# Pairwise bilinear interactions in f32: the first two quads as tiles of eight nodes by 16 features, part of the adds by accumulating transfers, a third of the own tiles multiplied by GpSimd

### What does this kernel compute?

```python
# r_inputs: (2048, 40, 64) f32; param: (64, 780, 64) f32; 780 = pairs (i, j) with i < j of 40 nodes
p = inputs[:, rowidx]
q = inputs[:, colidx]
out = jnp.einsum('bie,fie,bif->bi', p, param, q)
return out[:, None, :]
```

### What was edited?

The two folded quads 0 and 1 become one set of eight nodes for the 16 moving pairs that lie past them: a fold4 tile has four slots, each with 16 features of all eight nodes. VectorE writes the four products of 128 x 2 x 512 f32 to `front` (two) and `back` (two). GpSimd issues a transfer of 1 MB from SBUF to SBUF that adds `back` onto `front`, goes on with its other work, and eight slots later adds the two halves of `front` into `low`. The number of slots stays 780; the tiles of a chunk fall from 105 to 89, the groups of sums from 105 to 89. Of the 60 own tiles, 20 are copied from PSUM by ScalarE to `spill` and multiplied there by GpSimd. Sums are taken in the order in which tiles become ready; a store takes the 16 rows that are used of each of the four quarters. The rings of buffers change as the constants show.

```diff
-MOVING = 14
-MULT = 13
-LOW = 14
+MOVING = 12
+MULT = 9
+LOW = 12
 HIGH = 4
+QUAD = 2
 TILES = 4
 LAG = 10
+LATE = 9
+FINAL = 8
 OWN = 4
 WARM = 4
-OUTS = 4
+OUTS = 2
+FOLD2_QUADS = [0] + list(range(2, NQ - 1))
 def chunk_tiles():
-    folds = [("fold", 2 * q + a, m) for q in range(1, NQ) for m in range(q) for a in range(2)]
+    fold2 = [("fold2", 2 * q + a, m) for q in range(1, NQ) for m in range(q) for a in range(2) if m > 1 or q == 1]
+    fold4 = [("fold4", a, 0) for a in range(4, N // 2)]
     own = [("own", d, k) for d in range(NQ // 2) for k in range(3)]
     out = []
-    for i, tile in enumerate(folds):
+    for i, tile in enumerate(fold2):
         out.append(tile)
-        if i % 6 == 5 and len(own) > 2:
+        if fold4 and i >= 1 + (16 - len(fold4)) * 50 // 16:
+            out.append(fold4.pop(0))
...
+        if len(own) > 2 and i >= 3 + (15 - len(own)) * 11 // 3:
             out.append(own.pop(0))
...
+KIND = [t[0] for _, t in ALL]
+NSLOT = [{"own": 1, "fold2": 2, "fold4": 4}[kind] for kind in KIND]
 FIRST_SLOT = [sum(NSLOT[:j]) for j in range(len(ALL) + 1)]
-FOLDS = [sum(n == 2 for n in NSLOT[:j]) for j in range(len(ALL) + 1)]
+LAST_SLOT = [FIRST_SLOT[j + 1] - 1 for j in range(len(ALL))]
...
+SPILLED = [j for j, (_, (kind, _, k)) in enumerate(ALL) if kind == "own" and k == 0]
+SPILLED_SLOTS = [FIRST_SLOT[j] for j in SPILLED]
+SPILLS = [sum(i < j for i in SPILLED) for j in range(len(ALL) + 1)]
+BY_DVE = [v - sum(s < v for s in SPILLED_SLOTS) for v in range(FIRST_SLOT[-1] + 1)]
+READY = [LAST_SLOT[j] + (LATE if KIND[j] == "fold4" else 0) for j in range(len(ALL))]
+SUM_ORDER = sorted(range(len(ALL)), key=lambda j: READY[j])
+PLACE = [SUM_ORDER.index(j) for j in range(len(ALL))]
...
+    for v in range(FIRST_SLOT[-1]):
+        out.append(("slot", v))
+        if g < NGROUPS and v >= READY[SUM_ORDER[g * TILES + TILES - 1]] + LAG:
             out.append(("sums", g))
             g += 1
...
+    if kind == "fold4":
+        return [(r, 2 * a + u) for r in range(8)]
+    if kind == "fold2":
...
+        oct8 = sb("oct8", [P, 4, CH])
...
+        front = sb("front", [P, QUAD, 2, 2, CH])
+        back = sb("back", [P, QUAD, 2, 2, CH])
+        spill = sb("spill", [P, 2, CH])
...
+        def low_of(j):
+            return low[:, PLACE[j] % LOW, :, :]
+        def sums_before_low(j):
+            return (PLACE[j] - LOW) // TILES + 1 if PLACE[j] >= LOW else 0
...
+            def wait_summands(tiles):
+                pe.wait_ge(prod_ready, max(BY_DVE[LAST_SLOT[j] + 1] for j in tiles))
+                for j in tiles:
+                    if j in SPILLED:
+                        pe.wait_ge(spill_prod_ready, SPILLS[j] + 1)
+                folds = [j for j in tiles if KIND[j] == "fold2"]
+                if folds:
+                    pe.wait_ge(fold2_ready, FOLD2[max(folds)] + 1)
+                folds = [j for j in tiles if KIND[j] == "fold4"]
+                if folds:
+                    pe.wait_ge(fold4_ready, FOLD4[max(folds)] + 1)
...
+                tiles = SUM_ORDER[g * TILES:(g + 1) * TILES]
                 wait_position_free(SUMS_AT[g])
+                if g == 0:
+                    pe.wait_ge(pick8_ready, 2)
                 if g < NGROUPS - 1:
-                    pe.wait_ge(prod_ready, FIRST_SLOT[end])
-                    pe.wait_ge(fold_ready, FOLDS[end])
-                for j in range(first, end):
+                    wait_summands(tiles)
+                for i, j in enumerate(tiles):
                     if g == NGROUPS - 1:
-                        pe.wait_ge(prod_ready, FIRST_SLOT[j + 1])
-                        pe.wait_ge(fold_ready, FOLDS[j + 1])
-                    s = (j - first) // 2
-                    pick = pick4 if NSLOT[j] == 2 else pick2
+                        wait_summands([j])
+                    s = i // 2
+                    pick = {"fold4": pick8, "fold2": pick4, "own": pick2}[KIND[j]]
                     for u in range(2):
-                        q = 2 * (j % 2) + u
-                        mm = pe.matmul(ps_sums(g)[32 * q:32 * q + 32, :], pick[:, 32 - 4 * s:64 - 4 * s], low[:, j % LOW, u, :],
+                        q = 2 * (i % 2) + u
+                        mm = pe.matmul(ps_sums(g)[32 * q:32 * q + 32, :], pick[:, 32 - 8 * s:64 - 8 * s], low_of(j)[:, u, :],
                                        start=s == 0, stop=s == TILES // 2 - 1)
...
+                if kind == "own" and j not in SPILLED:
                     n = own_no(ch, a, b)
                     dve.wait_ge(own_ready[n % OWN], 16 * (n // OWN + 1))
-                    product(v, low[:, j % LOW, :, :], xo[:, n % OWN, :, :])
-                else:
-                    n = mult_no(ch, b)
+                    wait_low_free(j)
+                    product(v, low_of(j), xo[:, n % OWN, :, :])
...
+                elif kind == "fold4":
+                    i = FOLD4[j]
+                    dve.wait_ge(oct_ready, 16 * (ch + 1))
+                    if i >= QUAD:
+                        dve.wait_ge(fold4_ready, i - QUAD + 1)
+                    for k in range(2):
+                        product(v + k, front[:, i % QUAD, k, :, :], twice(oct8[:, k, :]))
+                    if i >= QUAD:
+                        dve.wait_ge(back_added[i % QUAD], 16 * (i // QUAD))
+                    for k in range(2):
+                        product(v + 2 + k, back[:, i % QUAD, k, :, :], twice(oct8[:, 2 + k, :]))
...
+            def add_sums(j):
+                i = FOLD4[j]
+                pool.wait_ge(back_added[i % QUAD], 16 * (i // QUAD + 1))
+                wait_low_free(j)
+                pool.tensor_tensor(low_of(j), front[:, i % QUAD, 0, :, :], front[:, i % QUAD, 1, :, :],
+                                   ALU.add).then_inc(fold4_ready, 1)
+            waiting = []
+            for j, (ch, (kind, a, b)) in enumerate(ALL):
+                while waiting and LAST_SLOT[j] >= LAST_SLOT[waiting[0]] + FINAL:
+                    add_sums(waiting.pop(0))
+                if j in SPILLED:
+                    n = own_no(ch, a, b)
+                    pool.wait_ge(own_ready[n % OWN], 16 * (n // OWN + 1))
+                    pool.wait_ge(spill_ready, SPILLS[j] + 1)
+                    wait_low_free(j)
+                    pool.tensor_tensor(low_of(j), spill[:, :, :], xo[:, n % OWN, :, :],
+                                       ALU.mult).then_inc(spill_prod_ready, 1)
+                elif kind == "fold2":
+                    pool.wait_ge(prod_ready, BY_DVE[LAST_SLOT[j] + 1])
+                    pool.tensor_tensor(low_of(j), low_of(j), high[:, FOLD2[j] % HIGH, :, :],
+                                       ALU.add).then_inc(fold2_ready, 1)
+                elif kind == "fold4":
+                    i = FOLD4[j]
+                    pool.wait_ge(prod_ready, BY_DVE[LAST_SLOT[j] + 1])
+                    pool.dma_start(front[:, i % QUAD, :, :, :], back[:, i % QUAD, :, :, :],
+                                   accum_op=ALU.add).then_inc(back_added[i % QUAD], 16)
+                    waiting.append(j)
...
+            def spill_slot(i):
+                act.wait_ge(t_ready, SPILLED_SLOTS[i] + 1)
+                if i >= 1:
+                    act.wait_ge(spill_prod_ready, i)
+                act.activation(spill[:, :, :], ps_slot(SPILLED_SLOTS[i]), ACT.Copy).then_inc(spill_ready, 1)
+            def out_sums(g):
+                act.wait_ge(sums_done, g + 1)
+                if g >= OUTS:
+                    act.wait_ge(stored[g % OUTS], 64 * (g // OUTS))
+                act.activation(o_blk[:, g % OUTS, :], ps_sums(g), ACT.Copy).then_inc(sums_out, 1)
+                act.wait_ge(sums_out, g + 1)
+                for q in range(4):
+                    act.dma_start(out[g, q], o_blk[32 * q:32 * q + 16, g % OUTS, :]).then_inc(stored[g % OUTS], 16)
...
+            for what, i in ORDER:
+                if what == "sums":
+                    out_sums(i)
+                elif i in SPILLED_SLOTS:
+                    spill_slot(SPILLED_SLOTS.index(i))
...
+            def load_oct(ch):
+                if ch:
+                    end = tile_no(ch - 1, ("fold4", N // 2 - 1, 0))
+                    sp.wait_ge(prod_ready, BY_DVE[LAST_SLOT[end] + 1])
+                sp.dma_start(oct8[:, :, :], xo8[ch]).then_inc(oct_ready, 16)
```

More of the change, by code:

```diff
@@ L30 @@
 WSLOTS = 6
-MOVING = 14
-MULT = 13
-LOW = 14
+MOVING = 12
+MULT = 9
+LOW = 12
 HIGH = 4
+QUAD = 2
 TILES = 4
 LAG = 10
+LATE = 9
+FINAL = 8
 OWN = 4
 WARM = 4
-OUTS = 4
+OUTS = 2
+FOLD2_QUADS = [0] + list(range(2, NQ - 1))
 def chunk_tiles():
-    folds = [("fold", 2 * q + a, m) for q in range(1, NQ) for m in range(q) for a in range(2)]
+    fold2 = [("fold2", 2 * q + a, m) for q in range(1, NQ) for m in range(q) for a in range(2) if m > 1 or q == 1]
+    fold4 = [("fold4", a, 0) for a in range(4, N // 2)]
     own = [("own", d, k) for d in range(NQ // 2) for k in range(3)]
     out = []
-    for i, tile in enumerate(folds):
+    for i, tile in enumerate(fold2):
         out.append(tile)
```

(148 more changed lines are left out.)

1 line of the change is left out of this document (removed).

### Where does the old version spend its time?

One profiled execution on the slowest core, in us unless ns is written; L12 is line 12 of the kernel. 1 busy time (PEld: TensorE's weight loads), 2 busy tenths in 40 slices (PEclk: granted clock), 3 DMA queues, 4 the chain that ended last, 5 costly groups with the idle time before them and its releaser, 6 DMA issues.

```text
span 906.7 us, 12548 instructions
## 1 busy us (share of the span) xinstructions
PE 901.4 (99%) x4808; PEld 336.3 (37%) x4808; DVE 886.8 (98%) x789; ACT 64.0 (7%) x106; POOL 839.9 (93%) x364
## 2 busy tenths in 40 slices
PE   9999999999999999999999999999999999999998
PEld 3333333333333333333333333333333333333332
DVE  7999999999999999999999999999999999999997
ACT  0000000000000000000000000000000000000001
POOL 5999999999899999999989999999999999999997
PEclk9999999999999999999999999999999999999999
DMA  9544444366644543536664344343665444535321
GB/s 354 190 165 161 152 140 165 126 218 210 211 166 137 185 141 124 178 116 210 222 203 167 128 178 157 128 163 116 244 214 182 174 140 163 178 113 186 105 97 47
DMA packets 63275, 150.78 MB, mean 166 GB/s; under 512 B 7024, under 2 KB 7280, under 8 KB 63216
## 3 DMA queue, kind: packets, MB, share of 16 engines
q1 hardware_dynamic: 47808, 121.92, 39.4%
q10 hardware_dynamic: 15408, 28.06, 8.4%
HBM read 122.42 MB, written 27.53 MB: 165 GB/s over the span
## 4 chain that ended last, share of the span: by engine, by line
PE 96%; POOL 3%; DVE 0%; POOLq 0%; issue 0%; ACT 0%; DVEq 0%
PE ps L196 75%; PE ps L214 21%; POOL low L290 3%; PE ps L224 0%; POOLq L119 0%; DVE low L263 0%; DVE high L263 0%; ACT o_blk L301 0%; DVE zeros L245 0%; DVEq L262 0%
## 5 line engine op out<-in xcount | busy, mean ns | idle before, releaser
L290 POOL TENSOR_TENSOR low<-low,high 128x1024 f32<-128x1024 f32 x360 | 839.7, 2373 | 61.0 <-DVE high L263 59.8
L196 PE MATMUL ps<-moving,wT 64*128 64x512 f32 x3120 | 707.4, 599 | 0.5
L263 DVE TENSOR_TENSOR low<-ps,mult 128x1024 f32<-128x1024 f32 x360 | 437.9, 1216 | 10.1 <-PE ps L196 10.0
L196 PEld LDWEIGHTS ps<-moving,wT 64*128 64x128 f32 x3120 | 289.5, 186 | 419.2 <-issue 277.3
L263 DVE TENSOR_TENSOR high<-ps,mult 128x1024 f32<-128x1024 f32 x360 | 437.4, 1215 | 0.0
L214 PE MATMUL ps<-low,pick 128*32 128x512 f32 x1680 | 202.8, 598 | 0.4 <-POOL low L290 0.3
L301 ACT ACTIVATE o_blk<-ps 128x512 f32<-128x512 f32 x105 | 62.7, 597 | 838.2 <-PE ps L214 838.2
L214 PEld LDWEIGHTS ps<-low,pick 128*32 128x32 f32 x1680 | 44.3, 109 | 145.3 <-DVE low L263 71.7
L263 DVE TENSOR_TENSOR low<-ps,xo 128x1024 f32<-128x1024 f32 x60 | 72.7, 1217 | 2.5 <-PE ps L196 2.5
L224 PE MATMUL ps<-zeros 128*128 128x256 f32 x8 | 3.8, 654 | 1.1 <-DVE zeros L245 1.1
L224 PEld LDWEIGHTS ps<-zeros 128*128 128x128 f32 x8 | 2.5, 330 | 1.6 <-DVE zeros L245 1.1
## 6 DMA issues: line engine op xcount, KB each, us to landing
wT<-w SPq DMA_DIRECT2D x155, 320.0 KB, 2.9
xo<-xd SPq DMA_DIRECT2D x60, 512.0 KB, 4.0
out<-o_blk ACTq DMA_DIRECT2D x105, 256.0 KB, 2.0
moving<-xv SPq DMA_DIRECT2D x79, 256.0 KB, 4.7
mult<-xm SPq DMA_DIRECT2D x35, 512.0 KB, 4.5
moving<-xv ACTq DMA_DIRECT2D x1, 256.0 KB, 3.4
mult<-xm SPq DMA_DIRECT2D x1, 256.0 KB, 4.0
mult<-xm ACTq DMA_DIRECT2D x1, 256.0 KB, 4.3
```

The costliest lines, as they stand in the source:

```text
L196: mm = pe.matmul(ps_slot(v)[:, u, :], wT[rows, v // GROUP % WSLOTS, v % GROUP * P:v % GROUP * P + P], moving_of(ch, pairs[u])[rows, :], st ...
L263: dve.tensor_tensor(to, ps_slot(v), by, ALU.mult).then_inc(prod_ready, 1)
L290: pool.tensor_tensor(low[:, j % LOW, :, :], low[:, j % LOW, :, :], high[:, FOLDS[j] % HIGH, :, :], ALU.add).then_inc(fold_ready, 1)
```

### What were the times without the change?

| | |
|---|---|
| median of 3 runs | 908.36 us (907.53 to 908.66) |
| profiled execution, its own time | 908.52 us |
| its span in the profile | 906.7 us |
| TensorE busy | 901.4 us (99%) |
| VectorE busy | 886.8 us (98%) |
| GpSimd busy | 839.9 us (93%) |
| ScalarE busy | 64.0 us (7%) |
| DMA | 150.78 MB, mean 166 GB/s |

### What happened to the run time?

Change in run time: +1.4%.

The kernel became slower: 919.54 us (median of 4 runs, 917.53 to 927.26) against 908.41 before, ratio 1.014 (95% interval 1.0104 to 1.0175). The forecast was 886 us. The profiled execution took 917.73 us, its span is 916.0 us.

What follows compares the result with a forecast made beforehand. VectorE was taken to stay the bound, with 760 products of 1.13 us (859 us); 908.4 less 22.6 us for 20 products moved off it gave 885.8, forecast as 886 us, range 876 to 904.

Steps and rivals of the forecast that it cites:

- Step 1: On GpSimd: 316 adds and multiplies take 749 us; 64 transfer issues, about 1 us each, fit the 110 us of room.
- The prediction's case for slower: On GpSimd: adding transfers land after 11 us, it stands about 2 us longer in 64 periods, about 1,010 us; slower 0.22.
- Step 2: On the 1 MB transfers: issue about 1 us, plain landing about 7 us; no term for delaying other transfers.
- Step 3: On VectorE: 20 products fewer save 22.6 us; 16 fewer groups of sums, 31 us, only keep TensorE below VectorE.
- Step 4: At the kernel's start and end: head and tail stay, so no time is added or saved there.

### Why was the prediction wrong?

The prediction said 886 us: 20 products off VectorE, 1.13 us each, 22.6 us saved, with VectorE still the bound and the transfers fitting into GpSimd's spare time. Measured were 919.54 us, 11.1 us slower than before.

**The main cause: the accumulating transfers, 64 of 1 MB.** The prediction gave them no time beyond their issue on GpSimd. With each cut to 64 KB and everything else kept, the kernel took 896.65 us, so the transferred bytes cost 22.9 us. They took 37.7% of the time of all 16 DMA engines. Adding is a large part of it: with a plain copy of the same bytes, which took 19.8% and landed after 5.7 us in place of 8.9, the kernel took 900.21 us. That is 2.78 against 5.40 us of all engines per transfer, a factor of 1.94. The Trainium skill, "Collectives: The Full Stack", section "The bandwidth ceiling: the fold count and why AG ≠ RS ≠ AR", says that a reducing transfer is slower than a copying one because it needs two source reads, and gives a measured ratio of 1.93 for collectives. The factor in this case's traces, from SBUF to SBUF, agrees; that the two reads are the reason, no run here shows.

**Step 1, "there is room for 110 us" on GpSimd.** The issue cost was estimated well, 1 us against 0.90 measured. The step that failed is counting GpSimd's room as a total. GpSimd works in order: it comes back for a transfer eight slots later and stands if it has not landed. It stood 36.2 us in 20 of the 64 cases, for up to 4.2 us, and its adds then freed VectorE's buffers late. With the same 1 MB transfers but no wait for the landing the kernel took 904.79 us: 14.8 of the 22.9 us are this wait. VectorE's waits fell from 36 to 25 us there, and the time from its last product to the end from 12.2 to 9.5 us. The prediction's case for slower named this mechanism, but put a landing at 11 us and a loss in each of the 64 periods (1,010 us); it lands after 8.9 us at the median, 7.0 to 13.6, and loses in a third of them.

**Step 2, what the transfers do to others, was left out.** The DMA engines went from 48% to 81% filled, and a 320 KB load of weights landed after 6.7 us in place of 2.9. The other 8.1 us, between 904.79 and 896.65, are with the transfers present and nobody on GpSimd waiting for them. In the one traced execution without GpSimd's wait, TensorE stood 7.4 us for ScalarE's copies of the 20 slots that were taken from VectorE (0.7 us with 64 KB): ScalarE can have four stores to issue before such a copy, and its store issues took 0.63 us each on average in place of 0.44. TensorE stood 0.9 us for moving loads. In the change as made the two were 6.0 and 5.4 us, and TensorE's granted clock fell, to 0.57 and 0.50, after a gap of either kind. How the 8.1 us divide over all executions was not isolated by a run. The split of each store into four and the smaller rings of buffers, which came with the change, were not undone either.

**Step 3, the 22.6 us counted in full, since dropping 16 groups of sums "keeps TensorE below VectorE".** In total it does. TensorE's own pace, where nothing holds it, is 0.86 us for a slot and 1.85 us for a group of sums, so 780 x 0.86 + 89 x 1.85 = 835 us, against 859 us for VectorE's 760 products. (The prediction's 0.9 and 1.93 us would give 874, but also 905 for the kernel before against VectorE's 881; they contain waiting and overlap.) What failed is again the counting of room as a total. Four slots or groups of sums are in flight, so behind a group of sums VectorE has at most three slots ahead, 3.4 us; if one of them is a taken slot, it has two, 2.3 us, while 1.85 us pass for the group and another 1.2 us until VectorE can start on the next slot. Three slots just cover this, two do not. With transfers of 64 KB every later gap of VectorE over 0.06 us lies close behind a group of sums, and the taken slots earned 6.4 us (903.06 without, 896.65 with them), not 22.6. When TensorE's sums were halved as well, 15.3 us more came back (881.38 us) and VectorE's gaps closed. A longer ring, which would test this without leaving sums out, was not run.

**Step 4, "Head and tail stay".** The tail did not: from VectorE's last product to the end it was 6.1 us before, 9.4 us with transfers of 64 KB and 12.2 us in the change as made.

The 16 dropped groups, which the prediction gave no gain of their own, are the likely source of the 4.6 us by which the kernel with small transfers and no taken slots (903.06 us) beat the one before (907.66): VectorE's waits fell from 12.5 to 6.6 us. New rings and stores differ there too, so this is argued and not shown.

**The two parts hurt each other.** With no slots taken, the 1 MB transfers cost 7.6 us (910.64 against 903.06): GpSimd stood even longer for landings, 59 us, but had 746 us of work and a VectorE that asked for less. The taken slots brought GpSimd 20 multiplies of 2.47 us, left VectorE less to do between GpSimd's adds, and put ScalarE's line of stores on the path; with the whole transfers they cost 8.9 us. That these three are what makes the difference is read from the waits; no run parts them.

In sum: 907.7 before, -4.6 for the new tiles with small transfers, -6.4 for the taken slots, +22.9 for the bytes of the 1 MB transfers beside them, 919.5 us.

### What carries over to other kernels?

When an engine at its limit is relieved, a comparison of totals is not enough: TensorE needed 835 us in all against VectorE's 859, and even with small transfers only 6.4 of the 22.6 us were earned. Ask how much work lies ready for the relieved engine while the engine that feeds it does its longest piece, and whether the change takes some of that work away. Price a transfer not only by its issue and its landing but by the time of all DMA engines that it takes, which other transfers lose, and an adding one at about twice a copy. An in-order engine that must come back for a transfer should come back later than the slowest landing under that load, not the median one.

### What did the hardware show that was not expected?

- An accumulating transfer of 1 MB from SBUF to SBUF took 5.40 us of all 16 DMA engines, a plain copy 2.78 us.
- Issuing a store took longer beside the 1 MB transfers: ScalarE's issues of 32 KB stores took 0.62 us each on average, against 0.44 us beside transfers of 64 KB (one was as long as 1.76 us in either kernel). Four in a row took 4.4 us in one place. In the kernel before, a 256 KB store was issued in 0.34 us.
- One gap of 2.3 us in TensorE's work, waiting for a load, was followed by a granted clock of 0.57 over the next 3 us, and VectorE stood 3.3 us; a gap of 2.7 us, waiting for ScalarE's copy, was followed by a clock of 0.50. Not every such gap was: one of 3.05 us, in the kernel in which GpSimd does not wait, was followed by a clock of 1.00.
